# Perceiver block on one core: key and value projections in column groups of 32, context loads issued by POOL

## Chip, cores, metric

One Trainium2 chip, one of its cores. The metric is the device time of one execution in microseconds; of several runs the median stands. TensorE is called PE here, VectorE DVE, ScalarE ACT, GpSimd POOL and SyncE SP, as in the profile.

## What is computed

A block of a perceiver on 32 batches of 64 tokens of 128 features: a cross attention with 16 heads of 8 features over 1601 context rows of 96 features, then a gated linear attention with a feed-forward part, then a routing over 64 slots. The change touches the first of the three alone:

```python
def _L0_xattn_ref(query, key_value, Wq, bq, Wk, bk, Wv, bv, Wo, bo):
    q = (query @ Wq + bq).reshape(B, Nq, H, D).transpose(0, 2, 1, 3)
    k = (key_value @ Wk + bk).reshape(B, Nkv, H, D).transpose(0, 2, 1, 3)
    v = (key_value @ Wv + bv).reshape(B, Nkv, H, D).transpose(0, 2, 1, 3)
    attn = jnp.einsum('bhqd,bhkd->bhqk', q, k) * scale
    attn = jax.nn.softmax(jnp.clip(attn, -CLAMP, CLAMP), axis=-1)
    x = jnp.einsum('bhqk,bhkd->bqhd', attn, v).reshape(B, Nq, Cq)
    return x @ Wo + bo
...
x = x + _L0_xattn_ref(_layernorm(x, axis=-1), ctx_768, ...)
x = x + _L0_attn_ref(_layernorm(x, axis=-1), ...)
x = x + _L0_ffn_ref(_layernorm(x, axis=-1), ...)
```

## The kernel before

Everything is kept transposed, features in partitions. The cross attention goes batch by batch, and two batches (u = 0 and 1) make one loop body j; there are HALF = 16 bodies, of which the first and the last are written out and 14 are a hardware loop. A batch's 1601 context rows are NB = 13 blocks of up to 128 rows (the last has 65), and for the keys four chunks of 512, 512, 512 and 65 columns.

Each engine has its own program, and semaphores tie them together. On PE (`pe_body`, line 471) a body has 13 steps. A step k is: the scores of two blocks, 2k+2 and 2k+3 (`pe_scores`, 64 rows by 128 columns, fp16, two row halves each); a part of the "turn"; in steps 1 and 3 of every body but the first a gather of the last body's sums (`pe_gather`, `pe_finish`, full 128 columns, fp32); and the product of the probabilities with the values for two blocks, 2k and 2k+1 (`pe_pv`, line 417, called pv below: a stationary operand of 32 columns in fp32, eight matmuls per block, the four column groups in turn). ACT takes the exponential of each block of scores (line 497), and five buffers of probabilities stand between it and pv.

The turn makes the keys and values that later batches need. It has 16 parts a body, t = 0 to 15: t = 0 to 3 are the values for u = 1, 4 to 7 the keys for the next body's u = 0, 8 to 11 the keys for its u = 1, and 12 to 15 the values for its u = 0 (`turn_part`). TURNS (line 48) puts one in each step, and two in steps 6, 9 and 12, where the second is the short one. A key part (`pe_keys`, line 339) is one matmul of the 96 x 128 weights against 512 or 65 context columns. A value part (`pe_values`, line 343) is up to four matmuls of a 96 x 128 context tile against the 96 x 128 weights. Both write to banks 6 and 7 of PSUM in turn, and part t waits until DVE has emptied part t-2 (`turn_out`). DVE splits the keys into two fp16 parts (lines 357 and 359, chained) and copies the values (line 395).

The keys then go through DRAM: SP stores them (`store_keys`, 6 DMAs a batch) and reads them back stacked (`stack_keys`, 12 DMAs a batch) in the layout that the scores take. SP also loads the contexts, two a body: `load_context(2j+3, 1)` behind turn 3, and `load_context(2j+4, 0)` behind turn 15 and behind all stores and stacks of the body (`turn_in`, lines 735 to 749). PE waits on `ctx_in[u]` ahead of parts 4 and 8. At the start SP issues the weights WA, context 0, the input X and context 1, in this order; later, behind the second weights WB, context 2.

POOL sets constants at the start and builds, per batch, the block form of the queries (`q_blocks`, line 407), when pv has finished with the buffer (`q_free`). PE's scores of a batch wait for it on `q_ready`.

If a sum of exponentials is out of range, a general form of the attention runs instead (`g_pe` and others, behind `If`); with these inputs it doesn't.

Of the kernel before, what the change touches and what calls it, by code (L numbers as in the profile page):

```python
# [20 lines left out]
P = 128  # L21
# [70 lines left out]
def perceiver(nc, x_t, ctx_t, w_a, w_b, out_t):  # L92
    with ExitStack() as stack:
# [20 lines left out]
        def w(name):  # L114
            a, col, rows, cols = WHERE[name]
            return (WA, WB)[a][0:rows, col:col + cols]
# [71 lines left out]
        s = Signals()  # L188
# [149 lines left out]

        def pe_keys(u, c, bank):
            k0, n = KCH[c]  # L340
            return PE.matmul(ps[:, bank, 0:n], w("x_wk"), ctx_sb[u][:, k0:k0 + n], start=True, stop=True)  # L341

        def pe_values(u, g, bank):

            for i in range(4 * g, min(4 * g + 4, NB)):
                k0, n = KBL[i]
                o = (i - 4 * g) * P
                mm = PE.matmul(ps[0:n, bank, o:o + P], ctx_sb[u][:, k0:k0 + n], w("x_wv"), start=True, stop=True)  # L348
            return mm

        def dve_keys(dve, c, bank, stacked, high):
# [353 lines left out]
        @block.sync  # L705
        def _(sp):
            sp.dma_start(WA[:, :], w_a).then_inc(s["wa_in"], 16)
            sp.dma_start(ctx_sb[0], ctx_t[0, :, :]).then_inc(ctx_in[0], 16)
            sp.dma_start(X[:, :], x_t).then_inc(s["x_in"], 16)
            sp.dma_start(ctx_sb[1], ctx_t[1, :, :]).then_inc(ctx_in[1], 16)  # L710
            for piece, (c, k0, k1) in enumerate(K_PIECES):
                sp.wait_ge(s["turn_out"], c + 1 + 2)
                store_keys(nc.sync, 0, piece)
            for piece in range(3):
                sp.wait_ge(k_stored[piece], 16 * K_STORES)
                stack_keys(nc.sync, 0, piece)
            sp.wait_ge(s["q_low"], NC)
            store_queries(nc.sync)
            sp.wait_ge(s["q_stored"], 32)
            stack_queries(nc.sync, 0)  # L720
            sp.dma_start(WB[:, :], w_b).then_inc(s["wb_in"], 16)
            sp.wait_ge(s["turn_ps"], 8)
            sp.dma_start(ctx_sb[0], ctx_t[2, :, :]).then_inc(ctx_in[0], 16)
            for piece, (c, k0, k1) in enumerate(K_PIECES):
                sp.wait_ge(s["turn_out"], 8 + c + 1 + 2)
                store_keys(nc.sync, 1, piece)
            for piece in range(3):
                sp.wait_ge(k_stored[piece], 2 * 16 * K_STORES)
                stack_keys(nc.sync, 1, piece)

            def load_context(b, u):
                sp.dma_start(ctx_sb[u], ctx_t[bass.ds(b, 1), :, :].rearrange("a c k -> (a c) k"))\
                    .then_inc(ctx_in[u], 16)

            def turn_in(j, last=False):
                sp.wait_ge(s["turn_ps"], turn(j, 3) + 1)
                load_context(2 * j + 3, 1)
                for u in range(2):
                    for piece, (c, k0, k1) in enumerate(K_PIECES):
                        sp.wait_ge(s["turn_out"], turn(j, 4 + 4 * u + c) + 3)  # L740
                        store_keys(nc.sync, u, piece)
                    for piece in range(3):
                        sp.wait_ge(k_stored[piece], 16 * K_STORES * (2 * j + 3 + u))
                        if piece == 0:
                            sp.wait_ge(s["score_ps"], NB * (2 * j + 1 + u))
                        stack_keys(nc.sync, u, piece)
                if not last:
                    sp.wait_ge(s["turn_ps"], turn(j, 15) + 1)
                    load_context(2 * j + 4, 0)

            with sp.Fori(0, HALF - 2) as j:
                turn_in(j)
            turn_in(HALF - 2, last=True)
            sp.wait_ge(s["flag_ready"], 1)
            f = sp.value_load(flag[0:1, 0:1])
            with sp.If(f < P):
                with sp.Fori(0, B) as b:
                    g_load(sp, b)

            sp.wait_ge(s["gla_step"], 2 + 3 * NC)  # L760
            for k in range(4):
                for a in range(3):
                    sp.dma_start(v_stack[k][32 * a:32 * a + 32, :], v_parts[a][32 * k:32 * k + 32, :])\
                        .then_inc(s["v_stacked"], 16)
            for c in range(NC):
                sp.wait_ge(s["final"], c + 1)
                sp.dma_start(out_t[:, c * CH:(c + 1) * CH], chunk(AT, c)).then_inc(s["out_done"], 16)
            sp.wait_ge(s["out_done"], 16 * NC)

        @block.gpsimd  # L770
        def _(pool):
            for u in range(2):
                G.memset(v_sb[u][:, :, :, 16:32], 1.0).then_inc(s["ones_set"], 1)
            pool.wait_ge(s["wa_in"], 16)
            G.tensor_copy(back.rearrange("p (k n) -> p k n", n=P),
                          w("pick").unsqueeze(2).broadcast_to([P, NC * SUBS[""], P])).then_inc(s["back_set"], 1)
            pool.wait_ge(s["q_stacked"], 16 * Q_COPIES)
            with pool.Fori(0, HALF) as j:
                for u in range(2):
                    pool.wait_ge(s["q_free"], 2 * j + u + 1)  # L780
                    q_blocks(2 * j + u, u).then_inc(s["q_ready"], 1)
            pool.wait_ge(s["flag_ready"], 1)
            f = pool.value_load(flag[0:1, 0:1])
            with pool.If(f < P):
                with pool.Fori(0, B) as b:
                    pool.wait_ge(s["g_done"], b + 1)
                    g_q_blocks(b).then_inc(s["g_q"], 1)
            for v in range(D):
                for c in range(QS_POOL):
                    pool.wait_ge(s["scan"], v + 1)  # L790
                    if v >= 2:
                        pool.wait_ge(s["osum_ps"], summed(v - 2, c))
                    query_state(G, v, c).then_inc(s["qs"], 1)
            for c in range(NC):
                pool.wait_ge(s["x2"], c + 1)
                G.tensor_tensor(chunk(X, c), chunk(X, c), chunk(slot(10), c), ALU.add).then_inc(s["x12"], 1)
            pool.wait_ge(s["qs"], QS_POOL * D)
            pool.wait_ge(s["qs_dve"], D)
            G.memset(alphas, 0.0).then_inc(s["zeroed"], 1)
            pool.wait_ge(s["top"], NT)  # L800
            G.tensor_tensor(expo, logits, top[:, :, 0:1].broadcast_to([P, NT, SLOTS]), ALU.subtract)\
                .then_inc(s["shifted"], 1)
            pool.wait_ge(s["si_ps"], NC)
            G.memset(slot(7), 0.0).then_inc(s["zeroed"], 1)
# [608 lines left out]
```

## Time and profile before

| | us |
|---|---|
| median of 3 runs | 972.8 (972.22 to 973.64) |
| profiled execution, device time | 971.0 |
| profiled execution, span from first to last instruction | 969.2 |
| PE busy, share of the span | 857.2, 88% |
| ACT busy | 514.4, 53% |
| DVE busy | 487.6, 50% |
| POOL busy | 91.9, 9% |
| mean granted clock of PE | 0.944 |

The cross attention takes the time from the start to about 640 us, the rest of the block what is behind it. The profile is of one execution. PE's busy time counts matmuls that overlap each other once, and their ends are modelled, so that the starts of records are the firmer numbers. An fp32 matmul appears as two records, an fp16 one as one. "PEld" are the loads of the stationary operand. SPq rows are DMA issues on SP's queue, not work.

### The profile page before, as it was taken

What the parts mean: (1) busy time and instruction counts of PE and PEld (TensorE: products, weight loads), DVE (VectorE), ACT (ScalarE), POOL (GpSimd) and SP (SyncE); (2) the same over time, 40 slices, a digit from 0 to 9 for tenths busy, and PEclk for the clock granted to TensorE, in tenths of its full rate; (3) what the DMA queues carried; (4) which work ended last, traced back from release to release, by engine and by line L of the source; (5) the groups of instructions that cost most, each with busy time, mean ns of one, the idle gap of its engine ahead of it and who ended that gap; (6) DMA issues with size and microseconds to landing.
All of it is one profiled execution on the core that took longest, in us unless ns stands there. A gap on an engine that the chain in (4) does not pass through costs nothing.

```text
span 969.2 us, 29763 instructions
## 1 busy us (share of the span) xinstructions
PE 857.2 (88%) x12430; PEld 594.4 (61%) x12430; DVE 487.6 (50%) x788; ACT 514.4 (53%) x571; POOL 91.9 (9%) x70
## 2 busy tenths in 40 slices
PE   6559999999999999999999999969675679976977
PEld 4345776777777777777777777746221245456366
DVE  4504445345345345345445445228499754354564
ACT  1136776777777777777777777833400041241622
POOL 2000000000000000000000000000055520000000
PEclk9669999999999999999999999989888799997989
DMA  7698677886887786786786786400200000000001
GB/s 201 111 270 199 160 171 155 179 178 153 176 178 156 173 182 155 173 182 156 172 182 156 171 185 154 103 3 1 65 0 1 1 1 0 1 1 0 1 1 44
DMA packets 88692, 110.29 MB, mean 114 GB/s; under 512 B 10192, under 2 KB 83920, under 8 KB 88272
## 3 DMA queue, kind: packets, MB, share of 16 engines
q1 hardware_dynamic: 88528, 108.73, 49.6%
q10 hardware_dynamic: 128, 1.05, 0.9%
q8 instruction: 27, 0.44, 0.2%
q14 instruction: 9, 0.07, 0.0%
HBM read 79.83 MB, written 28.33 MB: 112 GB/s over the span
## 4 chain that ended last, share of the span: by engine, by line
PE 72%; DVE 14%; DMA 6%; issue 3%; SPq 3%; ACT 1%; DVEq 0%; ACTq 0%
PE PS L428 20%; PE PS L460 11%; PE PS L341 11%; PE PS L348 10%; DVE arena L1182 4%; PE PS L233 3%; DMA k_turn<-arena 3%; DVE arena L1174 3%; PE PS L403 3%; PE PS L640 2%; DMA arena<-ctx_t 2%; SPq L379 2%; PE PS L241 2%; PE PS L220 2%; PE PS L880 1%
## 5 line engine op out<-in xcount | busy, mean ns | idle before, releaser
L497 ACT ACTIVATE arena<-PS 128x1024 f32<-128x1024 f32 (+1 forms) x416 | 402.5, 1021 | 174.4 <-PE PS L460 173.8
L428 PE MATMUL PS<-arena 128*32 128x128 f32 x6656 | 226.4, 276 | 0.0
L428 PEld LDWEIGHTS PS<-arena 128*32 128x32 f32 x6656 | 170.3, 109 | 63.1 <-ACT arena L497 44.6
L395 DVE COPY arena<-PS 128x512 f32<-128x512 f32 (+1 forms) x128 | 74.1, 589 | 210.0 <-PE PS L348 210.0
L460 PE MATMUL PS<-arena 64*128 64x128 f16 (+1 forms) x3328 | 135.6, 219 | 21.1 <-issue 18.5
L460 PEld LDWEIGHTS PS<-arena 64*128 64x128 f16 (+1 forms) x3328 | 97.9, 97 | 64.0 <-issue 49.5
L357 DVE TENSOR_SCALAR arena<-PS,WA 128x512 f16<-128x512 f32 (+1 forms) x128 | 81.0, 633 | 100.7 <-PE PS L341 100.7
L341 PE MATMUL PS<-arena,WA 96*128 96x512 f32 (+1 forms) x256 | 119.2, 571 | 10.8 <-DMA arena<-ctx_t 10.2
L348 PE MATMUL PS<-WA,arena 96*128 96x128 f32 (+1 forms) x832 | 123.4, 291 | 1.6 <-DVE QT L1107 1.6
L348 PEld LDWEIGHTS PS<-WA,arena 96*128 96x128 f32 (+1 forms) x832 | 100.6, 190 | 14.0 <-DVE QT L1107 2.5
L409 POOL TENSOR_TENSOR arena<-arena,WA 128x512 f16<-128x512 f32 x32 | 33.3, 1043 | 571.8 <-PE PS L428 519.7
L359 DVE SCALAR_TENSOR_TENSOR arena<-PS,WA,arena 128x512 f16<-128x512 f32 (+1 forms) x128 | 81.4, 636 | 4.5
L341 PEld LDWEIGHTS PS<-arena,WA 96*128 96x128 f32 x256 | 42.7, 197 | 42.8 <-issue 25.8
L1031 ACT COPY arena<-PS 128x512 f32<-128x512 f32 x4 | 2.2, 587 | 83.0 <-PE PS L665 83.0
L640 PE MATMUL PS<-arena,WB 128*128 128x512 f32 x96 | 42.9, 596 | 2.0 <-DVE arena L1191 1.4
L1182 DVE TENSOR_TENSOR_SCAN arena<-arena 128x2048 f32<-128x2048 f32 x8 | 39.3, 4912 | 0.3
L233 PE MATMUL PS<-stat,back 128*128 128x128 f32 x224 | 28.2, 288 | 10.9 <-DVE stat L273 5.5
L665 PE MATMUL PS<-arena,WB 128*128 128x512 f32 x32 | 23.3, 865 | 15.7 <-DVE arena L630 15.4
L233 PEld LDWEIGHTS PS<-stat,back 128*128 128x128 f32 x224 | 27.1, 202 | 12.3 <-DVE stat L273 6.4
L665 PE MATMUL PS<-AT,WB 128*128 128x512 f32 x32 | 22.2, 823 | 14.0 <-DVE AT L630 13.0
L403 PE MATMUL PS<-arena,WB 128*128 128x128 f32 x256 | 33.7, 274 | 0.5 <-DVE arena L533 0.5
L640 PEld LDWEIGHTS PS<-arena,WB 128*128 128x128 f32 x96 | 17.7, 190 | 23.7 <-issue 18.1
(182 smaller groups left out, 696.6 us busy)
## 6 DMA issues: line engine op xcount, KB each, us to landing
arena<-k_turn SPq DMA_DIRECT2D x256, 128.0 KB, 3.5
arena<-ctx_t SPq DMA_DIRECT2D x32, 600.4 KB, 5.5
arena<-k_turn SPq DMA_DIRECT2D x128, 144.2 KB, 4.0
k_turn<-arena SPq DMA_DIRECT2D x128, 128.0 KB, 3.0
k_turn<-arena SPq DMA_DIRECT2D x64, 144.2 KB, 2.9
WB<-w_b SPq DMA_DIRECT2D x1, 4106.5 KB, 27.4
arena<-arena SPq DMA_DIRECT2D x12, 128.0 KB, 2.4
X<-x_t SPq DMA_DIRECT2D x1, 1024.0 KB, 7.2
```

What stands on the lines that cost most here:

```text
L233: mm = PE.matmul(ps[:, bank, k * n:(k + 1) * n], matrix[:, at:at + P], stats[:, 0:n], start=True, stop=True)
L341: return PE.matmul(ps[:, bank, 0:n], w("x_wk"), ctx_sb[u][:, k0:k0 + n], start=True, stop=True)
L348: mm = PE.matmul(ps[0:n, bank, o:o + P], ctx_sb[u][:, k0:k0 + n], w("x_wv"), start=True, stop=True)
L357: V.tensor_scalar(hi, ps[:, bank, 0:n], bias("x_bk"), None, ALU.add).then_inc(s["k_high"], 1)
L359: V.scalar_tensor_tensor(lo, ps[:, bank, 0:n], bias("x_bk"), hi, ALU.add, ALU.subtract)\
L395: return V.tensor_copy(v_sb[u][0:rows, 4 * g:4 * g + n, :, 0:16], ps[0:rows, bank, 0:n * P].rearrange("p (n h m) -> p n h m", n=n, h=PAIRS))
L403: mm = PE.matmul(ps[:, bank, at:at + width], w(("sel_num", "sel_den")[k])[:, i * P:(i + 1) * P], o[:, i * width:(i + 1) * width], start=(i ...
L428: mm = PE.matmul(ps[32 * c:32 * c + 32, 4 + u, r * P:(r + 1) * P], v_sb[u][0:rows, i, h, :], p_sb[buf][0:rows, h * P:(h + 1) * P], start=( ...
L460: mm = PE.matmul(ps[0:rows, 2 * par + half, g * P:(g + 1) * P], k_stack[u][part, g, k0:k0 + rows], q_bd[u][part, g, :, :].rearrange("p e q ...
L497: A.activation(p_sb[P_RING[NB * u + i]][0:rows, :].rearrange("p (a n) -> p a n", a=2), ps[0:rows, 2 * par:2 * par + 2, :], ACT.Exp).then_i ...
L640: PE.matmul(ps[0:rows, banks + c, :], weight, chunk(src, c), start=True, stop=True)\
L1182: V.tensor_tensor_scan(slot(11 + v % 2), slot(7), slot(9 + v % 2), 0.0, ALU.mult, ALU.add)\
```

## The change

Each key matmul of 128 stationary columns becomes four of 32, one per column group, into partitions 32m to 32m+31 of the same bank, and each value matmul becomes up to four, of 32 context rows each (for the block of 65 rows: 32, 32 and 1). The semaphore is raised by the last of them. All context loads go from SP to POOL: contexts 0 and 1 first of all, context 2 behind the first two blocks of queries, and in the loop POOL's program takes the waits on `turn_ps` that SP had, between those on `q_free`. SP keeps its stores and stacks.

```diff
         def pe_keys(u, c, bank):
             k0, n = KCH[c]
-            return PE.matmul(ps[:, bank, 0:n], w("x_wk"), ctx_sb[u][:, k0:k0 + n], start=True, stop=True)
+            for m in range(4):
+                cols = slice(32 * m, 32 * m + 32)
+                mm = PE.matmul(ps[cols, bank, 0:n], w("x_wk")[:, cols], ctx_sb[u][:, k0:k0 + n], start=True, stop=True)
+            return mm
...
                 o = (i - 4 * g) * P
-                mm = PE.matmul(ps[0:n, bank, o:o + P], ctx_sb[u][:, k0:k0 + n], w("x_wv"), start=True, stop=True)
+                for m in range(0, n, 32):
+                    rows = min(32, n - m)
+                    mm = PE.matmul(ps[m:m + rows, bank, o:o + P], ctx_sb[u][:, k0 + m:k0 + m + rows], w("x_wv"),
+                                   start=True, stop=True)
...
         @block.sync
             sp.dma_start(WA[:, :], w_a).then_inc(s["wa_in"], 16)
-            sp.dma_start(ctx_sb[0], ctx_t[0, :, :]).then_inc(ctx_in[0], 16)
             sp.dma_start(X[:, :], x_t).then_inc(s["x_in"], 16)
-            sp.dma_start(ctx_sb[1], ctx_t[1, :, :]).then_inc(ctx_in[1], 16)
...
             sp.dma_start(WB[:, :], w_b).then_inc(s["wb_in"], 16)
-            sp.wait_ge(s["turn_ps"], 8)
-            sp.dma_start(ctx_sb[0], ctx_t[2, :, :]).then_inc(ctx_in[0], 16)
...
-            def turn_in(j, last=False):
-                sp.wait_ge(s["turn_ps"], turn(j, 3) + 1)
-                load_context(2 * j + 3, 1)
+            def turn_in(j):
...
-                if not last:
-                    sp.wait_ge(s["turn_ps"], turn(j, 15) + 1)
-                    load_context(2 * j + 4, 0)
...
         @block.gpsimd
+            for u in range(2):
+                nc.gpsimd.dma_start(ctx_sb[u], ctx_t[u, :, :]).then_inc(ctx_in[u], 16)
...
             pool.wait_ge(s["q_stacked"], 16 * Q_COPIES)
-            with pool.Fori(0, HALF) as j:
-                for u in range(2):
-                    pool.wait_ge(s["q_free"], 2 * j + u + 1)
-                    q_blocks(2 * j + u, u).then_inc(s["q_ready"], 1)
+            for u in range(2):
+                q_blocks(u, u).then_inc(s["q_ready"], 1)
+            pool.wait_ge(s["turn_ps"], 8)
+            nc.gpsimd.dma_start(ctx_sb[0], ctx_t[2, :, :]).then_inc(ctx_in[0], 16)
+
+            def turn_in(j, last=False):
+                pool.wait_ge(s["turn_ps"], turn(j, 3) + 1)
+                load_context(2 * j + 3, 1)
+                pool.wait_ge(s["q_free"], 2 * j + 3)
+                q_blocks(2 * j + 2, 0).then_inc(s["q_ready"], 1)
+                if not last:
+                    pool.wait_ge(s["turn_ps"], turn(j, 15) + 1)
+                    load_context(2 * j + 4, 0)
+                pool.wait_ge(s["q_free"], 2 * j + 4)
+                q_blocks(2 * j + 3, 1).then_inc(s["q_ready"], 1)
```

## Rows read from the trace of the kernel before

**Rows 1.** The page's 40 slices of 24 us: busy tenths of PE.

```profile
PE   6559999999999999999999999969675679976977
```

**Rows 2.** Busy time by engine in one stretch: busy (records), clock, DMA share, GB/s.

```profile
392.00:428.00 36.00, 36.00 (x712) 27.03 (x704) 17.08 (x32) 26.31 (x28) 2.09 (x2) 1.00 0.78 170
```

**Rows 3.** Timeline of PE, 385 to 421: start, length, engine, line, operation, tiles, records.

```profile
385.08 1.16 PE L348 MATMUL PS<-WA,arena 96*128 96x128 f32 x8
386.17 1.08 PE L428 MATMUL PS<-arena 128*32 128x128 f32 x32
387.18 0.64 PE L460 MATMUL PS<-arena 64*128 64x128 f16 x16
387.75 1.16 PE L348 MATMUL PS<-WA,arena 96*128 96x128 f32 x8
...
391.73 1.08 PE L428 MATMUL PS<-arena 128*32 128x128 f32 x32
...
395.98 1.16 PE L348 MATMUL PS<-WA,arena 96*128 96x128 f32 x8
...
397.96 1.08 PE L428 MATMUL PS<-arena 128*32 128x128 f32 x32
...
402.21 0.43 PE L348 MATMUL PS<-WA,arena 96*65 96x128 f32 x2
...
403.47 1.08 PE L428 MATMUL PS<-arena 128*32 128x128 f32 x32
...
405.05 1.13 PE L341 MATMUL PS<-arena,WA 96*128 96x512 f32 x2
406.11 1.08 PE L428 MATMUL PS<-arena 128*32 128x128 f32 x32
...
410.35 1.29 PE L341 MATMUL PS<-arena,WA 96*128 96x512 f32 x4
411.57 1.08 PE L428 MATMUL PS<-arena 65*32 65x128 f32 x32
...
421.24 1.16 PE L348 MATMUL PS<-WA,arena 96*128 96x128 f32 x8
```

**Rows 4.** Timeline of PE in three narrow windows: records in flight, first one's start.

```profile
388.63 0.28 PE L348 MATMUL PS<-WA,arena 96*128 96x128 f32 x1
388.84 0.32 PE L428 MATMUL PS<-arena 128*32 128x128 f32 x4
...
389.63 0.28 PE L428 MATMUL PS<-arena 128*32 128x128 f32 x3
...
405.59 0.59 PE L341 MATMUL PS<-arena,WA 96*128 96x512 f32 x1
```

**Rows 5.** Timeline of ACT at the start of a body, and of DVE at step 6.

```profile
389.59 1.28 ACT L497 ACT_TABLE_LOAD   x1
390.89 1.94 ACT L497 ACTIVATE arena<-PS 128x1024 f32<-128x1024 f32 x2
...
412.30 0.75 DVE L359 SCALAR_TENSOR_TENSOR arena<-PS,WA,arena 128x512 f16<-128x512 f32 x1
```

**Rows 6.** Timeline of SP, and the page's DMA issues (KB each, median us to landing).

```profile
399.01 4.17 SPq L732 DMA_DIRECT2D arena<-ctx_t  x2
...
arena<-ctx_t SPq DMA_DIRECT2D x32, 600.4 KB, 5.5
```

**Rows 7.** PE's waits by line (total, times, longest); timeline of SP and PE, body 0.

```profile
PE PS L341 <- DMA arena<-ctx_t: 10.2, 3, 6.2
...
69.73 8.54 SPq L379 DMA_DIRECT2D arena<-k_turn  x12
...
84.38 1.13 PE L341 MATMUL PS<-arena,WA 96*128 96x512 f32 x2 [2.26 <-DMA arena<-ctx_t]
...
89.63 1.08 PE L428 MATMUL PS<-arena 128*32 128x128 f32 x32
```

**Rows 8.** The chain that ended last, at its start: start, length, what.

```profile
1.20 4.96 DMA arena<-ctx_t
```

More of the change, by code:

```diff
@@ L729, in _ @@
                 stack_keys(nc.sync, 1, piece)
-            def load_context(b, u):
-                sp.dma_start(ctx_sb[u], ctx_t[bass.ds(b, 1), :, :].rearrange("a c k -> (a c) k"))\
-                    .then_inc(ctx_in[u], 16)
-            def turn_in(j, last=False):
-                sp.wait_ge(s["turn_ps"], turn(j, 3) + 1)
-                load_context(2 * j + 3, 1)
+            def turn_in(j):
                 for u in range(2):
@@ L746, in turn_in @@
                         stack_keys(nc.sync, u, piece)
-                if not last:
-                    sp.wait_ge(s["turn_ps"], turn(j, 15) + 1)
-                    load_context(2 * j + 4, 0)
             with sp.Fori(0, HALF - 2) as j:
                 turn_in(j)
-            turn_in(HALF - 2, last=True)
+            turn_in(HALF - 2)
             sp.wait_ge(s["flag_ready"], 1)
@@ L777, in _, with load_context @@
             pool.wait_ge(s["q_stacked"], 16 * Q_COPIES)
-            with pool.Fori(0, HALF) as j:
-                for u in range(2):
-                    pool.wait_ge(s["q_free"], 2 * j + u + 1)
-                    q_blocks(2 * j + u, u).then_inc(s["q_ready"], 1)
+            for u in range(2):
+                q_blocks(u, u).then_inc(s["q_ready"], 1)
+            pool.wait_ge(s["turn_ps"], 8)
+            nc.gpsimd.dma_start(ctx_sb[0], ctx_t[2, :, :]).then_inc(ctx_in[0], 16)
+            def load_context(b, u):
+                nc.gpsimd.dma_start(ctx_sb[u], ctx_t[bass.ds(b, 1), :, :].rearrange("a c k -> (a c) k"))\
+                    .then_inc(ctx_in[u], 16)
+            def turn_in(j, last=False):
[8 more added lines that the diff above has]
+                q_blocks(2 * j + 3, 1).then_inc(s["q_ready"], 1)
+            with pool.Fori(0, HALF - 2) as j:
+                turn_in(j)
+            turn_in(HALF - 2, last=True)
             pool.wait_ge(s["flag_ready"], 1)
```

## Prediction, made before the changed kernel was run

> **What bounds the kernel now.** I read the forty slices first. PE is at nine tenths or more from about 65 us to about 640 us; behind that lies the tail, which the change does not touch [rows 1]. The stretch table of one such piece confirms it: PE 36.00 of 36.00 us, ACT 26.31, DVE 17.08, granted clock 1.00 (2.4 GHz) [rows 2]. So 14 loop bodies (j = 1 to 14) and the two unrolled ones cost what PE's program costs. The timeline of PE then gives that program's price list. A body is 36.16 us (385.08 to 421.24) and has 13 steps. A step is scores 0.57 (387.18 to 387.75), one part of the turn, and the value product (pv) 1.01 (386.17 to 387.18). The turn's part is 1.09 for four value tiles (385.08 to 386.17), 1.06 for a key chunk of 512 (405.05 to 406.11), 1.22 for the chunks of 512 and 65 together (410.35 to 411.57) [rows 3]. The list of waits says that PE waited for a context 10.2 us in three places, 6.2 of them at the very start [rows 7].
>
> **Where a turn's part loses time.** Narrow windows show single records. pv's first four start at 388.84 and its last four at 389.63: seven intervals in 0.79 us, 0.11 each, each interval holding four records of 32 columns, one per column group. An fp32 matmul is two records, so 16 matmuls take 8 intervals. But the first score starts 0.22 behind the last pv group, and pv starts 0.21 behind the last value record (388.63 to 388.84) [rows 4]: where the form changes (128 columns, 32 columns, 64 rows) there is 0.10 to 0.11 on top. A value part in the old form has such a seam on both sides. A key chunk's second pass starts 0.54 behind its first and pv 0.52 behind that; without seam or unhidden weight load a pass is 0.52 - 0.10 = 0.42 to 0.43.
>
> **The change, part by part.** (a) Values: each 128-column tile becomes four of 32, so four tiles are 32 records in 8 intervals, pv's own form, and the seam to pv goes (rows 96, 128 or 65 in one form cost pv nothing where they mix, so I count no seam between 96 and 128 rows). New part: 0.79 + 0.11 = 0.90, 0.19 less. There are five such parts without a gather behind them: 0.95 us. (b) Keys: two passes of 0.43, all four groups side by side, plus 0.02: 0.88 against 1.06, 0.18 less, four times, 0.72. With the chunk of 65 two passes of 0.06 more: 0.99 against 1.22, twice 0.23, 0.46; if a pass cannot be shorter than pv's interval it is 0.11 each and 0.13 saved. (c) The gather keeps its 128-column form, and in two steps it stands between the values and pv. Before, value and gather shared a form: 1.98 (395.98 to 397.96) and, with the 65-row tile alone, 1.26 (402.21 to 403.47) [rows 3]. Now there is one seam more: 0.79 + 0.22 + 1.09 = 2.10, and 0.11 + 0.22 + 1.09 = 1.42: 0.12 and 0.16 lost. PE's program: 0.95 + 0.72 + 0.46 - 0.28 = 1.85 us less per body.
>
> Two neighbours take part of it back. ACT reloads its table once per body, 1.28 us from 389.59, so its next pair of exponentials ends at 390.89 + 1.94 = 392.83 [rows 5]; the score tile that needs the bank is the second of the step that begins behind the pv of 391.73, at 392.74, and starts at about 392.98 [rows 3]. That is 0.15 us of room, and the two steps ahead of it become 0.38 shorter: 0.2 lost. DVE takes two chained operations of 0.75 per key chunk; the chunk that shares its step is evicted at 412.30 + 0.75 = 413.05 [rows 5], and the turn after the next, which needs that bank, starts pv and scores later, 411.57 + 1.01 + 0.57 = 413.15. The step shrinks by 0.23, the eviction comes forward by under 0.1: about 0.08 lost, twice per body. Left: 1.85 - 0.35 = 1.5 us per body, 14 bodies, 21 us. Bounds per body: 0.5 (only the seam, below, and both neighbours' waits) to 2.0 (no neighbour waits, every first interval as short as the others).
>
> (d) The context loads leave SP. In the loop SP issues the first of a body's two at 399.01, at the end of 12 stack DMAs; a load lands 5.5 us later (median) [rows 6], 404.5, for a key chunk that starts at 405.05: half a microsecond of room. POOL has its condition (turn 15, the last work ahead of the pv of 391.73) some 13 us ahead of use. The other load keeps its time: turn 3 ends at about 402.5 and turn 8 starts at 413.15, 10.7 us, of which the landing takes 5.5. So POOL's issue price, which no row here shows, is hidden up to about 5 us; I bound it between 0.3, SP's instruction, and 3. POOL does nothing else in the loop but two blocks of queries per body. A block for batch 2j+2 waits for its load's issue ahead of it in POOL's queue; it is ready at step 6 and used at step 12, the other at step 12 and used at step 5 of the next body, so 3 us cost nothing. Only the ring changes, not the bytes. What this part gives: the two waits in bodies 0 and 2, 10.2 - 6.2 = 4.0 us [rows 7], and what follows the first: from 84.38 to 89.63 PE takes 5.25 us for two key parts, a pv and scores, 2 x 1.06 + 1.01 + 0.57 = 3.70 later on [rows 3, 7]: 1.5 us. And it is what makes (a) and (b) worth having: with the load still on SP, half a microsecond per body would be all that PE can come forward.
>
> (e) Body 0 and the ends. SP's stack of the second batch's keys starts at 69.73 and is 8.5 us of issues [rows 7]; the scores of step 5 need its first four DMAs landed. I can't read to a tenth how close that is to PE, so I count the 0.8 us of steps 0 to 4 at nothing. Steps 5 to 12 give 0.18 x 3 + 0.23 x 2 + 0.19 x 3 = 1.6, less 0.2 at ACT. The last body has four turns, two with gathers: 0.1. At the start the first context is the head of the chain: landed 4.96 us behind 1.20 [rows 8]. POOL issues it beside WA instead of behind it, but writes it in its own way and shares the engines with X: between 1 us gained and 3 lost, I take 0.5 lost.
>
> **Sum.** 21.0 + 4.0 + 1.5 + 1.4 + 0.1 - 0.5 = 27.5 us. The profiled execution took 971.0 (span 969.2 and 1.8 around it), the median is 972.8: 943.5 for a profiled run, **945 us** on the median.
>
> **Rules of the skill that speak against it.** The Trainium skill's "TensorE: Matmul & The Clock Gate" (Wait — 56ns, not 53.3ns?) says that start to start never falls below some 25 ns, and that with hardware decode off the sequencer spends about 62 ns on each MATMUL. By that second figure, as an estimate, a new step of 80 matmul records would need 4.96 us. The trace does not agree with the 62: 56 records are through in 2.67 us, 48 ns each. The same skill's "DMA: Bandwidth & Descriptors" (SWDGE vs HWDGE vs iDMA) says that POOL's DMAs have their descriptors written by software into SBUF, where VectorE can hold POOL off, while SP's are immune. No run so far shows such a load; it is the second rival's mechanism.
>
> **Rivals.**
> 1. *Only the seam goes.* The key chunk's second weight load stays visible (0.54 - 0.43 = 0.11), as behind every first pass in the old form, and the 32-column groups start raggedly, 0.10 per part in all. Against it: pv's first group with all its loads is through in 0.11 to 0.13. Gain per body 11 x 0.10 - 0.28 - 0.15 = 0.7, 10 us, with (d) and (e) 17: 956.
> 2. *POOL's loads are late.* DVE is busy 17.1 of 36 us [rows 2]; if POOL is held off until the loads have used up their 5 us of room, PE waits at step 7 of each body. At 1.5 us each the loop gains nothing: 972.8 - 4, about 969, within or near no change. For it: only that nothing shows POOL issuing. Against: five microseconds are much for one issue.
> 3. *PE's instructions don't come fast enough* (slower). A body has 712 pairs of load and matmul now; it gets 48 + 152 more: 912 pairs, 1824 instructions. Now PE takes one in 36.16 / 1424 = 25 ns over a body, and the price below that is not shown for longer than pv's own 64. The forecast needs 19 over the body and 15.4 in a step. From 19.8 ns per instruction on, the kernel is slower than before; at 21 a body is 38.3, 2.1 more, 15 bodies 32 us: 1000. For it: nothing here keeps up 15 ns over several steps. Against: inside pv 8 instructions pass per 0.11 us, 14 ns each.
> 4. *The change does not put the groups side by side* for 512 columns: passes of one group block the next group. pv, with the same order of groups, shows no such thing; counted with rival 3.
> 5. *More than forecast*: neither ACT nor DVE makes PE wait, and step 0 to 4 count too: 2.0 x 14 + 9: 935 or below.
>
> **Chances.** Forecast (938 to 951) 0.66; rival 1 0.12; rival 2 0.05; rivals 3 and 4 0.09; rival 5 0.08. To leave out no more than two in ten, the range takes the forecast, most of rival 1 and the near part of 5: 935 to 958. A measurement of this kernel tells 0.2%, 1.9 us, from no change. Faster: forecast, 1, 5 and most of 2: 0.88; within 0.2%: 0.03; slower 0.09.
>
> **What the profile after would show.** (a), (b): the value part and the pv part behind it without a seam, 0.88 to 0.90 from the one to the other; the key part 0.86 to 0.90. If rival 1 holds, 0.97 and more. (c): value and gather 2.1. The loop body 34.6 us. (d): no wait of PE for a context but the first; the load's issue 13 us ahead of its key chunk. Rival 2 shows as a wait for the context in every body, rival 3 as PE idle behind "issue", or as intervals of more than 0.11 in pv itself. ACT: one short wait of PE on L497's line per body. The forecast is wrong if the start shifts by more than 3 us, or if a stage that now hides (key stack, eviction) becomes last in each body.

## The result, and the profile after

The changed kernel takes **1034.4 us** (median of 4 runs, 1030.6 to 1038.0) beside 973.2 for the kernel before on the same chip (972.2 to 974.6): ratio 1.063, 95% interval 1.060 to 1.066. Forecast were 945 us. It is slower, to which I gave 0.09, where I gave 0.88 to faster. Three runs counted as slow (1610.6 us of e5, 1049.0 of e10 and 1241.7 of the kernel before) are left out of the medians and ratios below.

The page after, from its parts on busy time, slices and queues:

```profile
PE 861.3 (83%) x15630; PEld 596.4 (58%) x15630; DVE 487.7 (47%) x788; ACT 514.4 (50%) x571; POOL 109.5 (11%) x102
PE   5558989889889889898898898997957577995977
...
PEclk9669989999999899898898997998978888997989
...
q8 instruction: 149, 2.44, 1.0%
```

Against [rows 1], PE is no longer full in the loop: slices of 8 stand among those of 9, and the clock falls below full speed in them. The last row is the queue that brings PE's instructions (it is the one that grows when only PE's program is written out, 27 to 100 in e6); before, it was this:

```profile
q8 instruction: 27, 0.44, 0.2%
```

The stretch tables of the 14 loop bodies, from ACT's table load in the first to the one behind the last (length, busy time of PE with its records, of PEld, DVE, ACT, POOL, then granted clock, DMA share, GB/s). Before, then after:

```profile
98.53:606.80 508.27, 506.46 (x9921) 380.76 (x9916) 241.51 (x435) 370.68 (x378) 29.20 (x28) 1.00 0.77 169
```

```profile
100.20:670.11 569.91, 513.22 (x12720) 387.37 (x12712) 241.58 (x435) 370.67 (x378) 44.73 (x56) 0.93 0.64 155
```

The loop takes 61.6 us more, of the 64.2 by which the span grew (1033.4, 969.2); 1.7 lie ahead of it and 0.9 behind it. PE was idle 1.8 us in it before and is idle 56.7 after, and it is busy 6.8 us longer though its parts became shorter, at a clock of 0.93. The timeline of PE over one body of the changed kernel, with one line from an earlier body ahead of it, says where both sit; brackets name what ended an idle time:

```profile
227.61 0.64 PE L466 MATMUL PS<-arena 64*128 64x128 f16 x16 [1.82 <-issue]
...
427.88 1.04 PE L466 MATMUL PS<-arena 64*128 64x128 f16 x16 [3.91 <-issue]
428.84 1.93 PE L353 MATMUL PS<-WA,arena 96*32 96x128 f32 x32
430.55 1.93 PE L434 MATMUL PS<-arena 128*32 128x128 f32 x32
432.42 1.02 PE L466 MATMUL PS<-arena 64*128 64x128 f16 x16
433.37 1.08 PE L353 MATMUL PS<-WA,arena 96*32 96x128 f32 x32
...
435.47 1.08 PE L434 MATMUL PS<-arena 128*32 128x128 f32 x32
...
437.05 1.08 PE L353 MATMUL PS<-WA,arena 96*32 96x128 f32 x32
437.95 1.06 PE L434 MATMUL PS<-arena 128*32 128x128 f32 x32
...
439.51 0.41 PE L353 MATMUL PS<-WA,arena 96*32 96x128 f32 x6
...
440.94 1.08 PE L434 MATMUL PS<-arena 128*32 128x128 f32 x32
...
442.52 1.07 PE L343 MATMUL PS<-arena,WA 96*32 96x512 f32 x8
443.40 1.06 PE L434 MATMUL PS<-arena 128*32 128x128 f32 x32
...
447.42 1.18 PE L343 MATMUL PS<-arena,WA 96*32 96x512 f32 x16
448.42 1.06 PE L434 MATMUL PS<-arena 65*32 65x128 f32 x32
449.41 0.64 PE L466 MATMUL PS<-arena 64*128 64x128 f16 x16
450.15 1.06 PE L343 MATMUL PS<-arena,WA 96*32 96x512 f32 x8
...
468.29 1.04 PE L466 MATMUL PS<-arena 64*128 64x128 f16 x16 [3.43 <-issue]
```

Each part that the prediction modelled is there at its price: a value part 0.90 (437.05 to 437.95), a key part 0.88 (442.52 to 443.40), the pair 1.00 (447.42 to 448.42), the gather steps 2.10 and 1.43. But the body is 40.41 us long (427.88 to 468.29). At its top, the first instruction behind the jump back, PE stands idle 3.9 us behind "issue"; so it does at all 13 jumps back, for 3.2 to 4.1 us. Then its first step runs at half speed, scores 0.96, value part 1.71, pv 1.87. From 427.88 to 433.37 it takes 5.49 us where scores, value part, pv and scores cost 0.57 + 0.90 + 0.99 + 0.57 = 3.03 at full clock: 2.5 us on top. Behind eight of the 13 jumps PE stands idle once more at the scores of step 1, for 0.4 to 1.8 us (227.61 is the longest); the profile puts four of these to "issue" and four, of 0.8 us at most, to the DMA of a key stack. The stretch table of this place names the clock:

```profile
428.00:431.00 3.00, 3.00 (x60) 2.60 (x61) 0.16 (x1) 1.94 (x2) 0.00 (x0) 0.50 0.73 192
431.00:434.00 3.00, 3.00 (x68) 2.35 (x64) 0.54 (x1) 0.94 (x2) 0.00 (x0) 0.62 0.74 185
434.00:464.00 30.00, 29.80 (x776) 22.09 (x769) 15.43 (x28) 22.32 (x24) 1.59 (x2) 1.00 0.55 137
```

After the idle time 0.50 is granted (1.2 of 2.4 GHz), then a mixture, then 1.00. In the last row 1545 records of PE and PEld pass in 30 us, one per 19.4 ns, with 0.2 us of idle time: PE can take the new program close to the forecast's 19 ns, once it has it.

**The theory.** The change adds some 400 instructions to PE's loop body, from 1472 to 1873 as counted in the programs. The body no longer stays with PE's sequencer. Each jump back finds its target gone, PE idles until it has been fetched, and restarts at half clock. The rivals are rate (too many instructions, wherever they stand), the 32-column value matmuls themselves, and POOL's loads.

### The profile page after: what moved, and what is told of

The parts are those of the page before. It is cut to its first block, busy times and chain, and to the rows that moved or that the text cites. A ratio compares the mean times of both kernels' runs of the same rounds, so it can differ in the third digit from the quotient of the medians.

```text
span 1033.4 us, 36095 instructions
## 1 busy us (share of the span) xinstructions
PE 861.3 (83%) x15630; PEld 596.4 (58%) x15630; DVE 487.7 (47%) x788; ACT 514.4 (50%) x571; POOL 109.5 (11%) x102
## 3 DMA queue, kind: packets, MB, share of 16 engines
q1 hardware_dynamic: 84944, 89.05, 35.5%
## 4 chain that ended last, share of the span: by engine, by line
PE 62%; DVE 17%; issue 11%; ACT 5%; DMA 3%; SPq 2%; ACTq 0%; DVEq 0%; POOLq 0%
PE PS L434 13%; PE PS L343 10%; PE PS L466 9%; PE PS L353 8%; DVE arena L1196 4%; PE PS L409 4%; ACT arena L503 4%; PE PS L233 3%; DVE arena L1188 3%; PE PS L646 2%; DVE arena L365 2%; DVE arena L363 2%; PE PS L241 2%; PE PS L220 2%; DMA arena<-k_turn 2%
## 5 line engine op out<-in xcount | busy, mean ns | idle before, releaser
L434 PE MATMUL PS<-arena 128*32 128x128 f32 x6656 | 237.2, 282 | 1.2 <-issue 1.2
L434 PEld LDWEIGHTS PS<-arena 128*32 128x32 f32 x6656 | 194.3, 113 | 43.8 <-issue 37.8
L466 PE MATMUL PS<-arena 64*128 64x128 f16 (+1 forms) x3328 | 143.6, 227 | 78.5 <-issue 72.8
L353 PE MATMUL PS<-WA,arena 96*32 96x128 f32 (+1 forms) x3264 | 126.8, 296 | 3.3 <-DVE QT L1121 1.6
L343 PE MATMUL PS<-arena,WA 96*32 96x512 f32 (+1 forms) x1024 | 111.1, 531 | 11.3 <-DMA arena<-ctx_t 9.1
L353 PEld LDWEIGHTS PS<-WA,arena 96*32 96x32 f32 (+1 forms) x3264 | 92.1, 117 | 20.0 <-DVE arena L365 4.1
L779 POOL DMA_DIRECT2D arena<-ctx_t x29 | 15.9, 550 | 428.0 <-PE PS L353 413.3
L415 POOL TENSOR_TENSOR arena<-arena,WA 128x512 f16<-128x512 f32 (+1 forms) x32 | 33.4, 1045 | 188.4 <-PE PS L434 135.0
L343 PEld LDWEIGHTS PS<-arena,WA 96*32 96x32 f32 x1024 | 24.2, 111 | 49.2 <-issue 22.2
L409 PEld LDWEIGHTS PS<-arena,WB 128*128 128x128 f32 x256 | 33.2, 203 | 7.3 <-issue 6.5
```

The source lines that it names most:

```text
L343: mm = PE.matmul(ps[cols, bank, 0:n], w("x_wk")[:, cols], ctx_sb[u][:, k0:k0 + n], start=True, stop=True)
L353: mm = PE.matmul(ps[m:m + rows, bank, o:o + P], ctx_sb[u][:, k0 + m:k0 + m + rows], w("x_wv"), start=True, stop=True)
L409: mm = PE.matmul(ps[:, bank, at:at + width], w(("sel_num", "sel_den")[k])[:, i * P:(i + 1) * P], o[:, i * width:(i + 1) * width], start=(i ...
L434: mm = PE.matmul(ps[32 * c:32 * c + 32, 4 + u, r * P:(r + 1) * P], v_sb[u][0:rows, i, h, :], p_sb[buf][0:rows, h * P:(h + 1) * P], start=( ...
L466: mm = PE.matmul(ps[0:rows, 2 * par + half, g * P:(g + 1) * P], k_stack[u][part, g, k0:k0 + rows], q_bd[u][part, g, :, :].rearrange("p e q ...
```

## The experiments

All medians in us, with the ratio to the kernel before (whose median is 972.8 to 973.2 in each set). "Body" is the mean length of the 14 loop bodies, between ACT's table loads; "PE" the number of PE's instructions in the body that the loop repeats.

| kernel | PE | median | ratio, 95% | body | instruction packets |
|---|---|---|---|---|---|
| before | 1472 | 973.2 | | 36.3 | 27 |
| after | 1873 | 1034.4 | 1.060 to 1.066 | 40.7 | 149 |
| e1 loads on POOL only | 1472 | 968.6 | 0.994 to 0.997 | 36.2 | 27 |
| e2 e1 + keys | 1569 | 957.1 | 0.982 to 0.986 | 35.2 | 28 |
| e3 e1 + values | 1777 | 1077.2 | 1.101 to 1.109 | 44.1 | 148 |
| e10 e2 + one value turn | 1617 | 1037.4 | 1.057 to 1.068 | 41.3 | 119 |
| e8 e2 + two value turns | 1665 | 1087.5 | 1.111 to 1.121 | 44.7 | 147 |
| e14 e1 + two value turns | 1568 | 967.9 | 0.991 to 0.996 | 35.7 | 28 |
| e4 before, 2 bodies per loop | 2944 | 1055.1 | 1.078 to 1.088 | 42.4 | 117 |
| e5 after, written out | no loop | 971.0 | 0.995 to 1.000 | 36.3 | 125 |
| e11 e8, written out | no loop | 963.5 | 0.986 to 0.993 | 35.5 | 112 |
| e6 before, written out | no loop | 1029.6 | 1.051 to 1.064 | 40.3 | 100 |
| e12 e1, written out | no loop | 970.5 | 0.996 to 1.001 | 36.2 | 100 |
| e9 keys, loads on SP | 1569 | 965.4 | 0.990 to 0.995 | 35.7 | 28 |
| e7 e2, start on SP | 1569 | 957.3 | 0.979 to 0.988 | 35.2 | 28 |
| e13 e7, WB later | 1569 | 956.6 | 0.979 to 0.986 | 35.2 | 28 |

### One part at a time: e1, e2, e3

e1 takes the diff's SP and POOL parts with the old matmuls, e2 adds the keys, e3 the values instead. Against the changed kernel, e3 has the first of these edits, e2 the second, e1 both:

```diff
-            for m in range(4):
-                cols = slice(32 * m, 32 * m + 32)
-                mm = PE.matmul(ps[cols, bank, 0:n], w("x_wk")[:, cols], ctx_sb[u][:, k0:k0 + n], start=True, stop=True)
-            return mm
+            return PE.matmul(ps[:, bank, 0:n], w("x_wk"), ctx_sb[u][:, k0:k0 + n], start=True, stop=True)
...
-                for m in range(0, n, 32):
-                    rows = min(32, n - m)
-                    mm = PE.matmul(ps[m:m + rows, bank, o:o + P], ctx_sb[u][:, k0 + m:k0 + m + rows], w("x_wv"),
-                                   start=True, stop=True)
+                mm = PE.matmul(ps[0:n, bank, o:o + P], ctx_sb[u][:, k0:k0 + n], w("x_wv"), start=True, stop=True)
```

> The POOL part alone; all matmuls as before. Loop theory (PE's loop body of the changed kernel, 1873 instructions against 1472, no longer stays with PE's sequencer, so every jump back fetches code and stalls PE): body stays 1472, no stall, 27 instruction packets on q8 as before; time 973 + 2.8 (later first context) - 4.0 - 1.5 = about 970. POOL theory (the loads on POOL's queue are what slows the loop): about 1030.

> POOL part and keys in groups, values as before: body of about 1570 instructions. Loop theory: if 1570 still stays, 14 bodies save about 1.2 us each: 970 - 17 = 953, q8 near 27 packets; if not, a stall of 3 to 4 us and a slow restart at each of 14 jumps, about 1040. Issue theory (the sequencer can't feed groups of 32 columns, stall in proportion to the records added): a quarter of the loss, about 985.

> POOL part and values in groups, keys as before: body of about 1780 instructions. Loop theory: stall at each jump as in the changed kernel, 970 + 14 x (6.3 - 0.7) = 1048, q8 about 140 packets; if 1780 still stays, 960. Issue theory: three quarters of the loss, about 1018.

Measured: 968.6, 957.1 and 1077.2. The keys alone are a gain, and the values without the keys are worse than both together. The stretch table of e2's loop, and PE's wait for contexts in e1 (total, times, longest):

```profile
101.60:594.67 493.07, 490.31 (x10593) 370.19 (x10588) 241.53 (x435) 370.59 (x378) 44.73 (x56) 1.00 0.81 175
```

```profile
PE PS L341 <- DMA arena<-ctx_t: 10.3, 1, 10.3
```

A body of e2 is 493.07 / 14 = 35.22 us, full clock, PE idle 2.8 us in all 14. POOL's loads are innocent: in e1 PE waits for a context at the start alone. The trouble comes with the values, in two places of e3's body:

```profile
282.69 1.04 PE L463 MATMUL PS<-arena 64*128 64x128 f16 x16 [4.10 <-issue]
287.35 1.93 PE L431 MATMUL PS<-arena 128*32 128x128 f32 x32 [1.76 <-issue]
```

The first is the wait at the top of the body, as after. A second follows within 6 us at each of the 13 jumps, 0.7 to 2.8 us long; the changed kernel, with a larger body, has its second wait at only eight of them and elsewhere in the body. Why is open.

### The form or the size: e14, e10, e8

e14 gives the 32-column form to the values of turns 0 and 2 only, keys in the old form, and so has 1568 instructions, one fewer than e2. e10 and e8 add one or two such turns to e2, in steps of 48 instructions.

```diff
-                for m in range(0, n, 32):
-                    rows = min(32, n - m)
+                step = 32 if split else P
+                for m in range(0, n, step):
+                    rows = min(step, n - m)
...
-                pe_values(u, c, 6 + t % 2)
+                pe_values(u, c, 6 + t % 2, t in (0, 2))
```

In e10 the last line has (2,). The edit is the same in all three; e14 has the old `pe_keys` besides.

> The contexts from POOL and the value part as 32-column matmuls in turns 0 and 2 only, the keys as before: the loop body of PE is 1568 instructions, as many as in the kernel with grouped keys alone, which kept its loop. Theory A (only the size of the loop body costs, the grouped form itself is sound): the body stays, about 28 instruction packets for PE's queue, no idle time behind issue at the top of the body, two turns of five shorter by 0.19 us, a body about 0.4 us shorter than 36.17, and 963 us. Theory B (the grouped value matmuls, which came with the loss in each of the slow kernels, are themselves the trouble): 1000 us or more with idle time behind issue.

> Keys in groups and one long value part (turn 2): body of about 1617 instructions, between 1569, which stays, and 1665, which does not. If it stays: body 35.22 - 0.19 = 35.0, about 954.5. If not: over 1040 and over 120 packets.

> Keys in groups and two of the five long value parts (turns 0 and 2) too: a body of about 1665 instructions, between 1569, which stays, and 1777, which does not. If it still stays: body 35.22 - 2 x 0.19 + 0.2 at ACT's table load = 35.0, about 954. If not: about 1040 and over 120 instruction packets.

e14 keeps its loop: 28 packets and a body of 35.75, 0.42 less than e1's 36.17, as two turns of 0.19 should give. The value form is innocent. Its total gives only 0.7 us of those 14 x 0.42 = 5.9: in the profiled executions body 1 begins 5.8 us later than in e1 (104.62, 98.86), for a wait of 3.69 us in body 0 and a clock of 0.50 behind it (83.00 to 89.00). The value form is not shown to cause that wait: e12, whose program up to the loop is e1's, has one of 3.20 us at the same place, and e1 has none. The last experiments come to it.

96 instructions above e2, e8 has the wait in every body behind a jump, and a second one too, longer than the first in all but one. It falls between two matmuls of one block of scores, where PE waits for no semaphore:

```profile
283.41 0.35 PE L467 MATMUL PS<-arena 64*128 64x128 f16 x6 [3.50 <-issue]
288.77 0.73 PE L467 MATMUL PS<-arena 64*128 64x128 f16 x10 [5.01 <-issue]
```

So a body just over the edge costs most: 44.7 us at 1665 instructions, 44.1 at 1777, 40.7 at 1873. That order is measured; its reason, where the fetched pieces end in the body, is only a guess. Whether the edge also depends on where the loop begins in PE's program, which the same edits shift, was not tried. e10 lies on the edge. ACT's table loads mark its bodies, and PE's timeline shows the stall of the second one:

```profile
349.29 1.28 ACT L504 ACT_TABLE_LOAD   x1
...
384.30 1.28 ACT L504 ACT_TABLE_LOAD   x1
...
430.19 1.28 ACT L504 ACT_TABLE_LOAD   x1
```

```profile
392.47 1.03 PE L467 MATMUL PS<-arena 64*128 64x128 f16 x16 [4.95 <-issue]
```

One body of 35.0 and the next of 45.9, in the same execution, with the same instructions; three of the 13 bodies behind a jump were of the short kind. So here the body stays at 1569 instructions, sometimes at 1617, and not at 1665. Neither the form nor the rate does that.

### The old matmuls in a large loop body: e4

```diff
-            with pe.Fori(1, HALF - 1) as j:
-                pe_body(pe, j)
+            with pe.Fori(0, HALF // 2 - 1) as i:
+                pe_body(pe, 2 * i + 1)
+                pe_body(pe, 2 * i + 2)
```

> The kernel before, nothing changed but that PE's hardware loop runs 7 times over two bodies instead of 14 times over one: the same matmuls and waits in the same order, half as many jumps, 2944 instructions per pass. Loop theory: each of 7 jumps back now costs a fetch, 3.9 us of idle and a slow restart of 2.4, so 973 + 7 x 6.3 = 1017, with about 27 + 7 x 12 = 110 instruction packets. If the 32-column form (its instruction rate, its bank traffic) is what stalls PE: 973 and 27 packets.

Six jumps back in place of 13, not one new matmul, and 1055.1 us, more than expected. Its waits behind "issue" and for contexts:

```profile
PE PS L460 <- issue: 45.9, 7, 20.8
PE PS L348 <- issue: 7.0, 6, 1.7
PE PS L341 <- DMA arena<-ctx_t: 29.8, 9, 6.5
```

The first line is the start's wait and six more, as many as a loop of seven rounds has jumps back, one at the top of every second body (3.34 us ahead of 272.27, say); the second line is a shorter wait behind each of the six. Size alone makes them. What I had not expected is the third line, contexts that come late; e6 and e12 take that up.

### No jump at all: e5, e11

```diff
-            with pe.Fori(1, HALF - 1) as j:
+            for j in range(1, HALF - 1):
                 pe_body(pe, j)
```

> The changed kernel with PE's 14 loop bodies written out instead of a hardware loop; the same matmuls in the same order, no jump back. Loop theory: no stall every 40 us, body 34.1 to 34.6: 1034 - 14 x 6.3 = 946, with code fetched all along (over 149 packets). Issue theory and POOL theory: the same 1034 as the changed kernel.

> The kernel with keys and turns 0 and 2 in groups (1087 us with its loop of 1665 instructions), PE's 14 bodies written out. Loop theory: the stall at each jump is gone; about one packet per 5.4 us is asked for: 957 - 14 x 0.2 = 954, up to 965 where a packet is late. If the matmul forms stall PE: 1087 again.

e5 has every matmul of the changed kernel, and takes 971.0 in place of 1034.4; e11 has e8's and takes 963.5 in place of 1087.5. The jump back over a body of this size is the cause. But e5 is 25 us above what was expected. Its loop part, and two places of its timeline:

```profile
100.85:608.92 508.07, 489.30 (x12720) 367.27 (x12712) 241.53 (x435) 370.22 (x378) 44.73 (x56) 1.00 0.75 173
```

```profile
261.81 0.38 PE L353 MATMUL PS<-WA,arena 96*32 96x128 f32 x3 [1.99 <-issue]
...
263.73 1.94 PE L434 MATMUL PS<-arena 128*32 128x128 f32 x32
265.59 0.63 PE L466 MATMUL PS<-arena 64*128 64x128 f16 x10
...
288.69 0.96 PE L466 MATMUL PS<-arena 64*128 64x128 f16 x16
289.57 1.08 PE L353 MATMUL PS<-WA,arena 96*32 96x128 f32 x32
...
308.07 0.64 PE L466 MATMUL PS<-arena 64*128 64x128 f16 x16
308.90 1.07 PE L343 MATMUL PS<-arena,WA 96*32 96x512 f32 x8 [0.19 <-DVE arena L365]
```

A program without jumps still has to come in piece by piece (98 packets more than e1's 27 for 13 more bodies, 7 to 8 in a body of 35 us), and where it is densest, in the value steps, it runs out now and then: 1.99 us here, and pv at half clock behind it, 1.86 to the scores behind it in place of 0.99. The 14 bodies have 18.8 us of idle time and a mean of 36.3, where an undisturbed one of 34.85 stands between the table loads at 285.95 and 320.80. So there are two costs: about 6 us at each jump, and, written out, about 1.4 us per body for streaming the dense program.

### The miss: e6, and e12

e6 is the same edit on the kernel before. By the theory it should have cost nothing.

> The kernel before with PE's 14 loop bodies written out: no jump, the same matmuls. Fetch theory (running straight on, code comes one packet of 256 instructions at a time; the unrolled changed kernel got one per 5.1 us in the mean and PE stood still for it in its dense value steps): here 1472 instructions per 36.17 us are one packet per 6.3 us, slow enough: body 36.17, time 973, over 100 packets. If writing the loop out costs by itself: the same excess as there, 20 to 30 us more.

It took 1029.6. PE had no wait behind "issue" in the loop; it waited for contexts:

```profile
PE PS L341 <- DMA arena<-ctx_t: 48.7, 16, 6.4
```

```profile
307.19 8.31 SPq L379 DMA_DIRECT2D arena<-k_turn  x12
```

In the kernel before the same twelve stack issues take 7.68 (at 306.52) and 7.67 (at 342.69). Here they take 8.31, and 8.71 at 336.20 (over the loop 7.8 to 9.4, median 8.5), and the context load queued behind them had half a microsecond of room [rows 3, 6]. e12 does the same to e1, whose loads are POOL's: the same matmuls, the same written-out program.

> The contexts from POOL with the old matmuls, and PE's fourteen bodies written out one after another, so that PE never jumps back. It differs from the written-out kernel before by one thing: the context loads are POOL's and not SP's. Theory A (the written-out kernel before lost 56 us because SP's stack issues became 8.3 to 8.8 us long under the stream of instruction packets, and its context loads, queued behind them, came late): here no matmul waits for a context after the start, the bodies stay near 36.2 us, and the time is about 970 us. Theory B (the instruction stream itself starves PE or all transfers, whoever issues them): 1010 to 1030 us, as there.

```profile
103.54:610.99 507.45, 507.15 (x9920) 381.11 (x9916) 241.55 (x435) 370.63 (x379) 44.76 (x56) 1.00 0.79 172
```

970.5 us, and PE idle 0.3 us in 14 bodies. So streaming the old program, 1472 instructions in 36.2 us, is free for PE; e6 lost its time at SP's queue. SP's twelve issues are slower in e12 too (8.3 to 9.6 us, one 7.7) than in e1 (alternately 7.7 and 7.9 to 8.6), which differs by the streaming alone. That instruction packets share something with them fits, but which resource it is wasn't tried.

### What POOL's loads are worth to the keys: e9

Against the kernel before, the keys alone:

```diff
-            return PE.matmul(ps[:, bank, 0:n], w("x_wk"), ctx_sb[u][:, k0:k0 + n], start=True, stop=True)
+            for m in range(4):
+                cols = slice(32 * m, 32 * m + 32)
+                mm = PE.matmul(ps[cols, bank, 0:n], w("x_wk")[:, cols], ctx_sb[u][:, k0:k0 + n], start=True, stop=True)
+            return mm
```

> Keys in groups, but all context loads on SP as before. Load theory (SP's first load of a body has half a microsecond of room, and its queue keeps its own pace only as far as PE's turns drive it): PE waits for a context in every body, about 0.5 us of 0.95 lost: 973 - 14 x 0.45 = 966. If SP's queue comes forward with PE: 973 - 13 = 960.

```profile
PE PS L343 <- DMA arena<-ctx_t: 16.8, 10, 7.0
```

965.4 against e2's 957.1. PE waits ten times, the start among them, and a body is 35.72 (100.81 to 600.83, over 14), 0.45 less than 36.17. The prediction's claim was that with the load on SP "half a microsecond per body would be all that PE can come forward"; this is it. On POOL the same keys give 0.95.

### The start and body 0: e7, e13

e7 is e2 with contexts 0 and 1 back on SP at the start, in their old places; they count on the semaphores of WA and X, and the first waits on these are raised to 32. e13 is e7 with SP's last edit, which moves WB's load behind the stores and the stack of batch 1's keys (SP's lines for these stand at the "..."):

```diff
+            sp.dma_start(ctx_sb[0], ctx_t[0, :, :]).then_inc(s["wa_in"], 16)
             sp.dma_start(X[:, :], x_t).then_inc(s["x_in"], 16)
+            sp.dma_start(ctx_sb[1], ctx_t[1, :, :]).then_inc(s["x_in"], 16)
...
             for u in range(2):
-                nc.gpsimd.dma_start(ctx_sb[u], ctx_t[u, :, :]).then_inc(ctx_in[u], 16)
-            for u in range(2):
```

```diff
-            sp.dma_start(WB[:, :], w_b).then_inc(s["wb_in"], 16)
...
+            sp.dma_start(WB[:, :], w_b).then_inc(s["wb_in"], 16)
```

> Keys in groups, values in the old form, loop loads on POOL, but contexts 0 and 1 at the start on SP's queue in the old place. Start theory (POOL's first load lands 2.8 us later than SP's did and the whole start is behind it): 957.1 - 2.8 = 954. Otherwise 957.

> Grouped keys, POOL's contexts in the loop, the first two contexts by SP, and the write of WB's load moved behind the stack of the next batch's keys in SP's order at the start. Theory A (the 3 us that the contexts on SP give at the start were eaten by the wait of body 0 for the key stack, 4.21 us in place of 2.36, because the stack stands behind WB's load in SP's queue): that wait goes, and the time is 952 to 954 us. Theory B (the stack ends late for another reason, its own twelve issues): the wait stays at about 4 us and the time is 957 us.

e7 has its first scores of batch 0 at 59.36 in place of 62.38, and ends at 957.3, as e2. In body 0 PE waits longer for the stacked keys of batch 1, a wait that the profile puts to "issue". Timelines of PE in e2, e7 and e13:

```profile
81.99 0.41 PE L463 MATMUL PS<-arena 64*128 64x128 f16 x8 [2.36 <-issue]
```

```profile
80.62 0.61 PE L463 MATMUL PS<-arena 64*128 64x128 f16 x8 [4.21 <-issue]
```

```profile
76.94 0.29 PE L463 MATMUL PS<-arena 64*128 64x128 f16 x4 [0.67 <-issue]
...
86.72 1.94 PE L343 MATMUL PS<-arena,WA 96*32 96x512 f32 x8 [4.49 <-DMA arena<-ctx_t]
```

With WB's 4 MB behind it, SP's stack begins at 58.12 in place of 71.16 and the wait is down to 0.67 us, as theory A said. The total does not follow: PE now waits 4.49 us for a context, whose load took 13.9 us (72.82 to 86.68, median of the changed kernel 5.0) while WB's, issued at 66.81, was in flight. The place of the wait moved, and 956.6 can't be told from 957.3. The wait for the stack is also in e14 (3.69 us at 83.38) and in e12 (3.20 at 82.06), and not in e1, which has e12's program up to the loop: with SP's queue in the old order it differs from one execution or chip to the other, and what sets it then is open.

**The best version** is e2, 957.1 us, 1.6% below the kernel before and 7.5% below the changed kernel; e7 and e13 can't be told from it.

## Why the prediction was wrong, step by step

- **The sum over the loop**, "14 loop bodies cost what PE's program costs", is the step that failed. It priced each part and took the instructions for present, so that a jump back cost nothing. Measured, a body that jumps back costs 41.1 us on average (135.41 to 670.11 in ACT's table loads, 13 bodies), the same body undisturbed 34.85: 6.3 us (about 3.6 of idle time behind the jump, the rest the lower clock and a second wait), 13 times, 82 us. The gain in the parts, 36.16 - 34.85 = 1.3 us in 14 bodies, is 18; the loop of before also held 2 us of waits (508.27 - 14 x 36.16): 82 - 18 - 2 = 62, what the loop grew by.
- **Rival 3** asked the right question with the wrong quantity. It weighed instructions as a rate, with a threshold of 19.8 ns, and priced that at 1000. The rate was nearly met (19.4 ns). What it missed is that the number of instructions in the body has an edge of its own. Its sign, idle time behind "issue", did show; its other sign, longer intervals within pv, showed only where the clock was below 1.00. With rival 4 it had 0.09. (The new body has 908 pairs, 12720 records in 14 bodies, not 912.) The row that could have warned was on the page of before: 27 instruction packets for the whole kernel, which fits a loop that was fetched once and kept; up to what size that holds, no row showed.
- **(a), (b), (c)**, the parts: 0.90, 0.88, 1.00, 2.10 and 1.43 were 0.90, 0.88, 0.99, 2.10 and 1.42. Right. Rivals 1 and 4 fell with them. pv became 0.99 in place of 1.01 where a 32-column part stands ahead of it, not forecast.
- **The neighbours**, ACT 0.2 and DVE twice 0.08, were too small. In e5's undisturbed body scores to value part takes 0.88 (288.69 to 289.57) in place of 0.57 behind the table load, 0.31 lost; and to the parts behind the two pairs 0.83 (308.07 to 308.90) and, as after at 449.41 to 450.15, 0.74: 0.26 and 0.17 lost. The body was to be 34.6 and is 34.85.
- **(d)**, POOL's loads: right. 0.55 us per issue, landed in 5.0 us (median), no wait for a context after the start [rows 7]; rival 2 fell. Page and timeline of after:

```profile
arena<-ctx_t POOLq DMA_DIRECT2D x32, 600.4 KB, 5.0
...
440.63 0.55 POOL L779 DMA_DIRECT2D arena<-ctx_t  x1 [15.25 <-PE PS L353]
```

- **(e)**, the start and body 0, was mis-sized. The chain begins with the first context in both kernels; before it took 4.96 us from 1.20 [rows 8], after 7.57 from 1.40:

```profile
1.40 7.57 DMA arena<-ctx_t
```

2.8 us lost where I took 0.5 (bounds -1 and 3); e1, with the same loads, waits 10.3, 4.1 more than before and outside the bounds. Body 0 was to become 5.2 us shorter, its context wait of 2.26 [rows 7] among them; from the first scores to body 1's table load it took 39.36 before (59.17 to 98.53) and 38.28 after (61.92 to 100.20). The wait for its key stack, counted at nothing, is 2.70 us there, and 2.24 (e5) to 6.66 (e11) in the others with POOL's loads in the loop, e1 (none) and e13 (0.67) excepted; e12 has it with the old matmuls. The changed kernel's body 0 has 1.20 behind "issue" besides.
- **The range**, 935 to 958, holds no kernel with the whole change: as built it takes 1034.4, written out 971.0. That e2 is at 957 says nothing for the sum, since e2 has the keys alone. With all 14 bodies at 34.85, e5 would be at 971.0 - 20.2 = 951; that is an estimate.

The Trainium skill, "Runtime: NRT & Kernel Launch" (Instruction fetch mechanics), says that a taken branch whose target isn't in the current window of two pages forces a fetch before execution can go on, and that kernels prefer full unrolling for it. The traces agree for bodies of 1665 instructions and more (3.2 to 5.3 us idle at the jump, gone without the loop in e5 and e11), and show no such cost at 1569 and below, which is more than two pages of 256. The same section gives PE 2048 instructions, in blocks of 256, and says that crossing a block is mostly hidden. If a body of up to 2048 stayed, 1873 instructions would have stayed; e8's 1665 did not. If crossing were hidden here too, e5 would have lost next to nothing; it lost 1.4 us per body, while e12 at 1472 instructions per body lost nothing.

## To carry to other kernels

Splitting a matmul into more and smaller ones is paid not only in time per instruction but in the size of the loop body: count an engine's instructions in the body before and after, and compare the instruction queue's packets. In these runs PE's body was kept at 1569 instructions and not at 1665. If an edit goes over the edge, spend the budget where it gives most per instruction (here the keys: 0.95 us for 96 instructions, against 0.4 us for 96 in the values), or write the loop out, and look at what else slows down then (e6). And before an edit is credited at a start or in a first iteration, look which transfer stands ahead of the next wait: e7's gain went into the wait for body 0's key stack, and e13's into the one behind it.

## What the runs showed of the hardware that was not expected

- PE's loop body has an edge in size, between 1569 and 1665 instructions, within which a jump is free, and on the edge the same loop behaves in two ways from one iteration to the next (35.0 or 45.9 us in e10).
- A jump beyond it costs 3.2 to 5.3 us of idle time and, through the clock that is granted behind it (0.50), some 2.5 us more.
- Written out, PE's program streams at one packet per 6 us without loss (e12, 73 packets more than e1 for 13 more bodies) and with gaps where it needs one per 5 (e5).
- SP's DMA issues became some 11% longer while PE's program was streamed (8.5 us, the median of e6, for twelve in place of 7.7), which cost 57 us in e6, where a load with half a microsecond of room was queued behind them.
